# A bound on the product gathers of a graph network, with zeros written ahead by ScalarE

## The diff under test

A source without incoming edge gets the index 65280 (NOWHERE) in place of EP. The gathers of mean1 and mean2 have a bound of EP - 1, beyond which an index moves nothing. So that such rows read as zero, ScalarE writes zeros into each GX buffer once TensorE has turned its contents, in mean0 for all chunks, in mean1 for all, in mean2 for all but the last eight. Each gather of the three stages waits for that write. The rows of zeros behind the tables, and their two writes at the start, are gone.

```diff
+NOWHERE = 65280
-    prod_table = [dram(f"mean_product{i}", (EP + P, D)) for i in range(3)]
+    prod_table = [dram(f"mean_product{i}", (EP, D)) for i in range(3)]
+        gx_cleared = signal("gx_cleared", U, 1, [("mean0", NC), ("mean1", NC), ("mean2", NC - U)])
-            for i in range(2):
-                sp.dma_start(prod_table[i][EP:EP + P, :], zrow[:, :]).then_inc(zero_out, 16)
-            sp.wait_ge(zero_out, 16 * 6)
+            sp.wait_ge(zero_out, 16 * 4)
-            def gather(buf, table, idx, c, sig):
+            def gather(buf, table, idx, c, sig, **bound):
                 for t in range(TPC):
                     pool.indirect_dma_start(buf[:, c.slot(U), t, :], None, table,
-                                            bass.IndirectOffsetOnAxis(ap=idx[:, c.slot(U), t:t + 1], axis=0)).then_inc(sig.of(c), 16)
+                                            bass.IndirectOffsetOnAxis(ap=idx[:, c.slot(U), t:t + 1], axis=0),
+                                            **bound).then_inc(sig.of(c), 16)
                 pool.wait_ge(m_turned.of(c), m_turned.after(c, U))
                 hold(pool, "pool")
-                gather(GX, x if c.phase == "mean0" else prod_table[int(c.phase[-1]) - 1], idx_a, c, gathered)
+                pool.wait_ge(gx_cleared.of(c), gx_cleared.free(c))
+                hold(pool, "pool")
+                if c.phase == "mean0":
+                    gather(GX, x, idx_a, c, gathered)
+                else:
+                    gather(GX, prod_table[int(c.phase[-1]) - 1], idx_a, c, gathered, bounds_check=EP - 1, oob_is_err=False)
                 if i:
                     m_stored.end(pool, f"mean{i - 1}")
-                    pool.wait_ge(zero_out, 16 * 6)
+                    gx_cleared.end(pool, f"mean{i - 1}")
+            def clear_rows(c):
+                act.wait_ge(m_turned.of(c), m_turned.after(c))
+                act.activation(GX[:, c.slot(U), :, :], zrow[:, :].rearrange("p (a d) -> p a d", a=1).to_broadcast([P, TPC, D]),
+                               ACT.Copy).then_inc(gx_cleared.of(c), 1)
-                    run(act, "mean0", [(0, mean_keep)], NC)
+                    run(act, "mean0", [(1, clear_rows), (0, mean_keep)], NC)
-                    run(act, f"mean{i}", [(3, mean_keep), (DENSE + 4, dense(keep_t)), (DENSE + 3, dense(keep_1)),
+                    run(act, f"mean{i}", [(3, mean_keep), (3, clear_rows, NC if i == 1 else NC - U), (DENSE + 4, dense(keep_t)), (DENSE + 3, dense(keep_1)),
                                           (DENSE + 2, dense(keep_2)), (DENSE + 1, dense(inverse_root)), (DENSE + 3, dense(bias_y))], NC)
-                link(dve.tensor_scalar(marks_r[:, :], marks_r[:, :], 0.5, float(E) / 2 - 1 - EP, ALU.mult, ALU.add))
+                link(dve.tensor_scalar(marks_r[:, :], marks_r[:, :], 0.5, float(E) / 2 - 1 - NOWHERE, ALU.mult, ALU.add))
-                    link(dve.tensor_scalar(marks_t[:, a, :], marks_g[:, a, :], float(EP), None, ALU.add))
+                    link(dve.tensor_scalar(marks_t[:, a, :], marks_g[:, a, :], float(NOWHERE), None, ALU.add))
```

## The computation

```python
src = randint(25000, 0, 50000)
dst = minimum((50000 * uniform(25000) ** 2.0).astype(int32), 49999)      # then sorted by dst

def _sage_conv(x, src, dst, Wl, bl, Wr):
    msg = x[src]
    summed = segment_sum(msg, dst, num_segments=N_NODES)
    cnt = segment_sum(ones, dst, num_segments=N_NODES)
    mean = summed / maximum(cnt, 1.0)[:, None]
    return mean @ Wl.T + bl + x @ Wr.T

h = relu(_sage_conv(x, src, dst, Wl0, bl0, Wr0))
h = relu(_sage_conv(h, src, dst, Wl1, bl1, Wr1))
h = _sage_conv(h, src, dst, Wl2, bl2, Wr2)
x = _layernorm(x + h)
```

## Where the time went without the edit

| | before |
|---|---|
| time, median of three runs | 2637.8 us (2636.3 to 2638.61) |
| span of the profiled execution | 2641.2 us |
| TensorE busy | 1787.9 us (68%) |
| VectorE busy | 1719.1 us (65%) |
| ScalarE busy | 1142.2 us (43%) |
| GpSimd busy | 1778.3 us (67%) |
| mean granted TensorE clock | 0.844 of full speed |
| moved by the software queue of the gathers and puts | 109.10 MB, 22.9% of 16 DMA engines' span |
| moved by the hardware queue | 246.46 MB, 30.9% of 16 DMA engines' span |

### One profiled run, no edit

One profiled execution on the slowest core, in us unless ns is written; L12 is line 12 of the kernel. 1 busy time (PEld: TensorE's weight loads), 2 busy tenths in 40 slices (PEclk: granted clock), 3 DMA queues, 4 the chain that ended last, 5 costly groups with the idle time before them and its releaser, 6 DMA issues.

```text
span 2641.2 us, 42521 instructions
## 1 busy us (share of the span) xinstructions
PE 1787.9 (68%) x9906; PEld 1270.0 (48%) x9906; DVE 1719.1 (65%) x5656; ACT 1142.2 (43%) x2655; POOL 1778.3 (67%) x1895
## 2 busy tenths in 40 slices
PE   4755667988879889676777663888788788770000
PEld 2335665656656656455555453555555555540000
DVE  7777886878767778565555533888788788871000
ACT  7951112545445545132222222776666666640000
POOL 0047775676657666467777777777777777776776
PEclk7558989999999999788888885999999999985555
DMA  0025666899989998544444613455545445433321
GB/s 20 1 65 145 166 158 137 187 175 187 182 173 184 202 176 182 152 139 122 129 134 133 171 59 106 145 158 155 145 139 151 144 147 153 148 95 106 93 92 51
DMA packets 366865, 357.05 MB, mean 135 GB/s; under 512 B 46547, under 2 KB 288862, under 8 KB 366722
## 3 DMA queue, kind: packets, MB, share of 16 engines
q1 hardware_dynamic: 310274, 246.46, 30.9%
q0 software_dynamic: 56448, 109.10, 22.9%
HBM read 232.89 MB, written 129.11 MB: 137 GB/s over the span
## 4 chain that ended last, share of the span: by engine, by line
POOL 23%; issue 21%; DVE 20%; PE 15%; DMA 9%; ACT 8%; DVEq 1%; SPq 1%; POOLq 1%; ACTq 0%
POOL hsrc L672 9%; POOL GX L672 8%; POOL out_dram L726 4%; DVE stats L1347 4%; PE bank L849 4%; DMA GX<-in_x_dram,idx_a 2%; PE bank L923 2%; PE bank L771 2%; PE bank L853 2%; ACT normed L1017 2%; DVE prod L1392 2%; DMA XN<-in_x_dram 2%; ACT hsrc L1062 2%; ACT normed L1018 2%; DVE res L1339 2%
## 5 line engine op out<-in xcount | busy, mean ns | idle before, releaser
L672 POOL DMA_INDIRECT GX<-mean_product,idx_a x392 | 416.2, 1062 | 125.4 <-issue 113.8
L672 POOL DMA_INDIRECT GX<-in_x_dram,idx_a x392 | 378.9, 967 | 117.8 <-issue 109.1
L849 PE MATMUL bank<-h,wt 128*128 128x512 f32 x588 | 328.2, 670 | 1.2 <-ACT h L1036 0.9
L1047 ACT ACTIVATE logv<-mv,eps 128x4 f32<-128x4 f32 x245 | 72.3, 295 | 518.7 <-DVE mv L1352 518.6
L726 POOL DMA_INDIRECT x_prime<-normed,idx_b x196 | 198.5, 1013 | 88.0 <-issue 81.7
L726 POOL DMA_INDIRECT out_dram<-XN,idx_b x196 | 193.1, 985 | 74.7 <-issue 63.4
L672 POOL DMA_INDIRECT hsrc<-x_prime,idx_d x196 | 190.3, 971 | 59.7 <-issue 59.7
L672 POOL DMA_INDIRECT GX<-in_edge_attr_dram,idx_a x196 | 189.3, 966 | 58.6 <-issue 54.1
L672 POOL DMA_INDIRECT hsrc<-x_prime,idx_c x196 | 186.3, 951 | 59.7 <-issue 59.7
L1385 DVE TENSOR_TENSOR_SCAN seg<-flag,seg,hsrc 128x512 f32<-128x512 bf16 x98 | 126.1, 1286 | 115.5 <-ACT hsrc L1062 73.4
L869 PEld LDWEIGHTS bank<-wt,h 128*128 128x128 f32 x1176 | 153.0, 194 | 49.8 <-issue 47.4
(11 more groups left out here) (222 smaller groups left out, 4584.2 us busy)
## 6 DMA issues: line engine op xcount, KB each, us to landing
mean_product<-prod SPq DMA_DIRECT2D x147, 256.0 KB, 4.0
hsrc<-mean_product SPq DMA_DIRECT2D x147, 256.0 KB, 4.3
XN<-in_x_dram SPq DMA_DIRECT2D x98, 256.0 KB, 6.4
x_prime<-normed SPq DMA_DIRECT2D x98, 256.0 KB
XN<-x_prime SPq DMA_DIRECT2D x98, 256.0 KB, 4.5
out_dram<-normed SPq DMA_DIRECT2D x98, 256.0 KB
flag<-same_dst_row SPq DMA_DIRECT2D x147, 128.0 KB, 5.5
XN<-low_row SPq DMA_DIRECT2D x98, 128.0 KB
```

The source lines that it names most:

```text
L672: pool.indirect_dma_start(buf[:, c.slot(U), t, :], None, table, bass.IndirectOffsetOnAxis(ap=idx[:, c.slot(U), t:t + 1], axis=0)).then_inc ...
L849: last = pe.matmul(psum[:, :], wt[:, T_R[i], :], before[:, c.slot(2), :], start=True, stop=not dst_phase)
L1047: act.activation(logv[:, s, :], mv[:, s, :, 1], ACT.Ln, bias=eps[:, 0:1]).then_inc(n_log.of(c), 1)
```

## On the chip

Run time went down by 1.1%.

The changed kernel takes 2606.09 us (median of four runs, 2602.66 to 2609.53) against 2637.69 us for the kernel before (median of four runs, 2636.3 to 2638.61); the ratio is 0.9894, 95% interval 0.9869 to 0.9919. The spans of the two profiled executions, 2607.7 and 2641.2 us, differ by 33.5 us.

The account below looks back on a forecast made before the run. The prediction took the second and third mean stages as a 5.89 us VectorE and ScalarE loop held up by loaded DMA queues. 2638 - 22 (fewer late transfers) + 2 (extra first-stage instructions) = 2618 us, 8 in 10 between 2602 and 2638.

Parts of the forecast that it names:

- The beat, held up by late transfers: Second and third mean stages: VectorE and ScalarE loop of 5.89 us a chunk, stretched to 6.14 us by loaded DMA queues.
- The estimate that 64% of the rows drop out: Gathers of the second and third mean stages: about 64% of edges have a source without incoming edge; their 512-byte rows go.
- About 14% of the bytes go: Per chunk, a gather is one of four 256 KB transfers beside 128 KB of flags; most late transfers should vanish.
- The size, 22 us less 2: Gain at most 0.25 us x 98 chunks = 24 us, 22 taken; 2 us charged for extra first-stage instructions.
- The zeros fit into ScalarE's idle time: ScalarE's 512-column write per chunk, near 583 ns, fits its 2.9 us idle before the logarithm, behind the keep.
- The 2 us charged to the first stage: First stage, GpSimd issuing without pause and ScalarE busy 29.26 of 245 us: 2 us for extra instructions.
- The way to the other side: Left-out rows still cost DMA slots, stalls stay, bound and waits cost GpSimd 0.1 us per chunk: 2648 us; slower 0.12.
- Its second half, a dearer gather: GpSimd, in each of 98 chunks: the bound and the waits cost 0.1 us.

## Afterwards

### Why the time came out within the range, with the cause partly wrong

**The main cause.** The kernel before sent every source without incoming edge to one row of zeros. These were 32,500 of the 50,176 gathered rows (the software queue moved 109.10 MB before and 92.46 MB after; 16.64 MB / 512 B), and reading that one row over and over is what filled the DMA engines. The software queue (packets, MB, share of 16 engines) from 440 to 1040 us, in this order: the kernel before; the kernel before with its zeros read from 128 rows in place of one; the same with rows scattered over the whole table in place of zeros (a kernel that leaves out the zeros and serves for its time alone); the changed kernel.

```profile
q0 software_dynamic: 11842, 24.29, 48.7%
...
q0 software_dynamic: 12292, 25.19, 19.1%
...
q0 software_dynamic: 12410, 25.45, 19.5%
...
q0 software_dynamic: 12338, 9.03, 7.2%
```

By these shares a moved row of 512 bytes took one engine on average 98 ns before (0.487 x 600 us x 16 engines, divided by 24.29 MB / 512 B), 37 and 38 ns with the reads spread, and 39 ns in the changed kernel. If the other 35% of the rows took 38 ns before too, the one row took an estimated 130 ns at each read. The Trainium skill, page "DMA: Bandwidth & Descriptors", section Specifications, gives about 27 GiB/s for one engine, by which 512 bytes take an estimated 18 ns. The runs show about twice that for scattered rows and about seven times that for the one row, so the measured numbers decide. With the reads spread over 128 rows, no bound, and all the bytes of before, the kernel took 0.9845 of the time before (with the bound alone, 0.9838). The DMA engines were at 0.91 to 0.94 in the two product stages and fell to 0.56 in the changed kernel, to 0.70 with the reads spread; the transfers of flags and node rows then no longer came late, and the loop ran through.

**The beat, held up by late transfers: right.** The forecast read a VectorE and ScalarE loop of 5.89 us a chunk, interrupted by late transfers. The beat after is 5.87 us, and four interruptions of three chunks each, with gaps of 6.67 to 12.76 us from one product scaling to the next, are gone. They, and not a faster loop, are the gain: the scan's wait for flags fell from 12.2 us to none and TensorE's for node rows from 15.3 us to none in the stretch 470 to 740 us.

**The estimate that 64% of the rows drop out: right.** It was 65%.

**"About 14% of the bytes go", and so the late transfers vanish: the step that failed.** The bytes were not it. With the reads spread over 128 rows of zeros no byte was saved, and the kernel took 2610.43 us against 2650.64 us for the kernel before beside it, a ratio of 0.9845 (0.9801 to 0.989), as with the bound and no zeros from ScalarE (0.9838). The DMA share did not fall by 14% but from 0.93 to 0.55 in the stretch 600 to 740 us. That the late transfers vanished was forecast for the wrong reason, and to that extent it was luck: leaving out those rows took about 14% of the bytes of the stages, and with them the reads of the one row, which were what had filled the engines. The trace of the kernel before had a sign that was not used. Its software queue in the first stage, 190 to 435 us, where rows of the node table are gathered:

```profile
q0 software_dynamic: 5756, 11.81, 22.1%
```

That is 38 ns a row, against 98 ns in the two product stages.

**The size, 22 us less 2: the term was too small.** The forecast took 0.25 us in each of 98 chunks, from 6.14 less a beat of 5.89, and kept a tenth back. Measured, 33 us were gained by the end of the third stage. The five gaps from which the forecast took its beat happened to be long; eight undisturbed gaps of the changed kernel (6.01, 5.91, 5.72, 5.72, 5.92, 5.72, 5.71, 6.02) average 5.84, and (6.14 - 5.84) x 98 is 29 us. The twelve long gaps say it directly: they add up to 101.07 us, 31 us more than twelve of 5.84. All of that was gained, not nine tenths.

**The zeros fit into ScalarE's idle time: right.** With the write and the waits but no bound the kernel took 0.9995 of the time before (0.9975 to 1.0015). The write took 618 ns a chunk, forecast near 583, and ScalarE's idle time before the logarithm, from 470 to 740 us, fell from 129.0 to 92.0 us. With the bound but no zeros, so that left-out rows keep what lay in the buffer, the last product scaling of the third stage came 613.0 us after that of the first, against 615.0 us in the changed kernel. The 2 us charged to the first stage did not show: its last product scaling began at 421.74 and 425.85 us in the two kernels with the zeros, and between 422.74 and 424.76 us in the four without.

**The way to the other side: did not come.** It said that a left-out row still costs its DMA slot, which would leave the stalls and end at 2648 us. The software queue's time fell from 604.8 us (22.9% of the span before) to 341.6 us (13.1% of the span after), and by row moved the changed kernel's gathers cost what ordinary ones do, 39 against 38 ns, so a left-out row cost next to nothing there. Its second half, a dearer gather, is real but harmless: the bound makes one gather 52 ns longer (median 945 to 997 ns), some 0.2 us a chunk. GpSimd had room for it: it waited 40.3 us for free buffers between 440 and 750 us before, and 10.4 us after.

**What stays open.** Why the reads of one row are slow, and why the late transfers came in two places of each stage and not evenly, was not traced. Whether the changed kernel or the spread is the better cure was not settled: the intervals of 0.9894 and 0.9845 overlap, and no run timed the two side by side.

### What to carry to other kernels

Where a gather sends many indices to one default row, count how many, and look at the time per row of its queue, not at the bytes: here 128 copies of that row, indexed by the node number modulo 128, cured what looked like a limit of bandwidth. The sign was a gather whose rows took 98 ns where another gather of the same kernel took 38. The write added to ScalarE was free here: it stands behind the instruction that releases the loop and in front of that engine's own wait.

### What the runs showed of the hardware

- Reads of one 512-byte row by many gathers kept a DMA engine busy an estimated 130 ns a row, against 37 ns over 128 rows and 38 ns over the table. Less than a third of the time of such a read is left, without any change in bytes.
- An index past the bound cost next to nothing in the queue: with 65% of the rows left out the DMA share of the product stages was 0.56 (with the bound alone 0.59 to 0.60), with all rows read from spread places 0.70. A bounded gather kept GpSimd busy 52 ns longer (945 to 997 ns).
- The number of packets of the software queue is 56,448 with and without the rows left out, so it doesn't show what was skipped; its MB do.
